# A transformer block on one core: a third score bank, one up bank, an earlier start of the weights, and a new order within each step

## The edit

The scores get three banks: the large half of a pair alternates between two, the small half has one, with the maxima in its upper columns, and the two halves are awaited separately. The up product has one bank for it. Four feed-forwards instead of six come ahead, from step -16, and the later ones start at step 10. GpSimd computes the shift of a norm. The weights load in halves on two queues; their sums and maxima over the partitions are made by products with ones and a turn on TensorE instead of reductions on GpSimd; ScalarE makes the high part of the attention's weights. The order within a step is new on every engine.

```diff
-FIRST_FFN = -15
-AHEAD = 6
+FIRST_FFN = -16
+AHEAD = 4
 FFN2_AT = 14
-FFN1_AT = 18
+FFN1_AT = 10
...
-        up_ps = ps("up_ps", [P, 2, 512])
+        up_ps = ps("up_ps", [P, 512])
...
-        score_ps = ps("score_ps", [P, 2, 512])
+        score_ps = ps("score_ps", [P, 3, 512])
...
-        neg_max = score_ps[:, 1, 2 * P:2 * P + 4]
+        neg_max = score_ps[:, 2, 2 * P:2 * P + 4]
...
             sp.dma_start(rows(0), x_dram[0]).then_inc(x_loaded[0], 16)
-            sp.dma_start(raw_up[:, :], w_up_t).then_inc(up_loaded, 16)
-            sp.dma_start(raw_down[:, :], w_down_t).then_inc(down_loaded, 16)
+            sp.dma_start(raw_up[:, 0:HID], w_up_t[:, 0:HID]).then_inc(up_loaded, 16)
+            sp.dma_start(raw_gate[:, 0:HID], w_gate_t[:, 0:HID]).then_inc(gate_loaded, 16)
             sp.dma_start(rows(1), x_dram[1]).then_inc(x_loaded[1], 16)
+            sp.dma_start(raw_down[:, 0:HID], w_down_t[:, 0:HID]).then_inc(down_loaded, 16)
+            sp.dma_start(raw_w[:, 0, :, :], wqkvo[:, 0, :, :]).then_inc(w_loaded, 16)
...
-                pe.wait_ge(exp_done[0], n)
+                if n >= 2:
+
+                    pe.wait_ge(exp_done[0], n - 1)
+                masked_scores(score_ps[:, n % 2, :].rearrange("p (j n) -> p j n", j=2), q_stk[:, b % 2, s, P:2 * P],
+                              k_pad[:, b % 2, 2 * s:2 * s + 2, :]).then_inc(scores_done[0], 1)
...
+            def scores_0(n):
...
                 pe.wait_ge(exp_done[1], n)
+                masked_scores(score_ps[:, 2, 0:2 * P].rearrange("p (j n) -> p j n", j=2), q_stk[:, b % 2, s, 0:P],
+                              k_pad[:, b % 2, 2 * s:2 * s + 2, 0:P]).then_inc(scores_done[1], 1)
...
-                if n >= 2:
-                    pe.wait_ge(silu_done, n - 1)
-                hidden_units(up_ps[:, n % 2, :], tern_up, f, b, r).then_inc(up_done, 1)
+                pe.wait_ge(silu_done, n)
+                hidden_units(up_ps[:, :], tern_up, f, b, r).then_inc(up_done, 1)
...
                 else:
+                    for n in pair_of(g, 0):
+                        scores_1(n)
+                    for n in pair_of(g, 0):
+                        scores_0(n)
                     for n in pair_of(g, 3):
                         product_v(n)
-                    for n in pair_of(g, 0):
-                        scores(n)
...
+            def sum_weight(n):
+
+                pe.wait_ge(abs_done, n + 1)
+                pe.matmul(weight_sums[n], ones, abs_sum[:, n:n + 1], start=True, stop=True).then_inc(sums_done, 1)
...
+            def turn_maxima():
+                pe.wait_ge(wmax_done, 1)
+                pe.transpose(w_max_row, w_max[:, :], ident_f[:, :]).then_inc(wmax_turned, 1)
...
+                else:
+                    for name, b in uses_of(g, "a"):
+                        misc(name, b)
+                    for n in pair_of(g, 1):
+                        prob_hi(n)
                     for b, tile in events(g, ROPE_HI):
                         rope_hi(b, tile)
                     for n in round_numbers(g, 0):
-                        hidden_hi(n)
...
+                        tanh(n)
                     for k, b in norms(g, "apply"):
                         norm_apply(k, b)
...
+                    for n in pair_of(g, 0):
+                        exps(n, 0)
                     for name, b in uses_of(g, "b"):
                         misc(name, b)
                     for n in pair_of(g, 0):
-                        exps(n, 0)
+                        exps(n, 1)
                     for n in round_numbers(g, 0):
                         hidden_hi(n)
...
             def exp_biases(n):
-                dve.wait_ge(max_done, n + 1)
-                dve.tensor_scalar(exp_bias[:, :], neg_max, exp_scale[:, :], None, ALU.mult).then_inc(bias_done, 1)
+                dve.wait_ge(max_done, 2 * (n + 1))
+                dve.tensor_scalar(exp_bias[:, n % 2, :], neg_max[:, :], exp_scale[:, :], None, ALU.mult).then_inc(bias_done, 1)
...
+            def norm_shift(k, b):
+
+                pool.wait_ge(rstd_done[k], b + 1)
+                for tile in range(NT):
+                    s = pool.tensor_scalar(shift[k][:, tile:tile + 1], mv[k][:, tile, 0:1], rstd[k][:, tile:tile + 1], -1.0,
+                                           ALU.mult, ALU.mult)
+                s.then_inc(shift_done[k], 1)
```

More of the change, by code:

```diff
@@ L62 @@
 PAIRS = NBATCH * SLOTS
-FIRST_FFN = -15
-AHEAD = 6
+FIRST_FFN = -16
+AHEAD = 4
 FFN2_AT = 14
-FFN1_AT = 18
+FFN1_AT = 10
 PT_BUFS = 2
-MAXIMA_AT = FIRST_FFN + 3
-ALL_MAXIMA_AT = FIRST_FFN + 3
-POWERS_AT = FIRST_FFN + 4
+SUM_UP_AT = FIRST_FFN - 4
+SUM_GATE_AT = FIRST_FFN + 0
+SUM_DOWN_AT = FIRST_FFN + 0
+SPLIT_HI_AT = FIRST_FFN + 4
+TERN_DOWN_AT = FIRST_FFN + 1
+MAXIMA_AT = FIRST_FFN + 0
+TOPS_AT = FIRST_FFN + 2
+POWERS_AT = FIRST_FFN + 3
+SPLIT_LO_AT = FIRST_FFN + 8
+CASTS_AT = FIRST_FFN + 4
+PE_DOWN_AT = FIRST_FFN + 1
+PE_TURN_AT = FIRST_FFN + 2
+PE_SPREAD_AT = FIRST_FFN + 3
 def plan_rounds():
@@ L101 @@
 NORM_LEAD = {
-    1: {"stats": 4, "mean": 4, "var": 2, "power": 2, "shift": 1, "apply": 1},
-    2: {"stats": 2, "mean": 2, "var": 2, "power": 2, "shift": 1, "apply": 1},
-    3: {"stats": 2, "mean": 2, "var": 2, "power": 1, "shift": 0, "apply": 0},
+    1: {"stats": 4, "mean": 4, "var": 4, "power": 2, "shift": 2, "apply": 1},
+    2: {"stats": 2, "mean": 2, "var": 2, "power": 2, "shift": 2, "apply": 1},
+    3: {"stats": 1, "mean": 1, "var": 1, "power": 1, "shift": 1, "apply": 0},
 }
@@ L110 @@
 ROPE_ADD = {-7: 0, -6: 1}
[L111 removed]
+ROPE_HI = {-5: 0, -4: 1}
 ROW_LO = {-5: 0, -3: 1}
@@ L158, in uses_of, with run_slots @@
     return MISC_AT.get((slot, place), [])
-def run_slots(engine_slot, before={}):
+def run_slots(engine_slot, before=()):
     for g in range(FIRST_SLOT, LAST_SLOT + 1):
-        if g in before:
-            before[g]()
+        for at, part in before:
+            if at == g:
+                part()
         engine_slot(g)
@@ L391, in three, with masked_scores, scores_1 @@
                 return [(a_hi, b_hi), (a_hi, b_lo), (a_lo, b_hi)]
-            def scores(n):
+            def masked_scores(dst, q, k):
+                pe.matmul(dst[:, :, -P:], ident_b[:, :], mask_b[:, :].rearrange("p (j n) -> p j n", j=2),
+                          start=True, stop=False, skip_group_check=True)
+                return pe.matmul(dst, q, k, start=False, stop=True, skip_group_check=True)
+            def scores_1(n):
                 b, s = divmod(n, SLOTS)
@@ L399, in scores @@
                         pe.wait_ge(stk_loaded[tile], 32 * (b + 1))
-                q = q_stk[:, b % 2, s, :]
-                k = k_pad[:, b % 2, 2 * s:2 * s + 2, :]
-                pe.wait_ge(exp_done[0], n)
[L404 to L407, removed]
-                pe.wait_ge(exp_done[1], n)
[L410 to L414, removed]
+                if n >= 2:
[3 more added lines that the diff above has]
+            def scores_0(n):
+                b, s = divmod(n, SLOTS)
+                if s == 0:
+                    pe.wait_ge(stk_loaded[0], 32 * (b + 1))
+                pe.wait_ge(exp_done[1], n)
+                masked_scores(score_ps[:, 2, 0:2 * P].rearrange("p (j n) -> p j n", j=2), q_stk[:, b % 2, s, 0:P],
+                              k_pad[:, b % 2, 2 * s:2 * s + 2, 0:P]).then_inc(scores_done[1], 1)
             def product_v(n):
@@ L518, in slot @@
                 if g < 0:
+                    for name, b in uses_of(g, "a"):
[4 more added lines that the diff above has]
+                        scores_0(n)
                     for r in round_of(g, 0):
                         up(*r)
-                    for n in pair_of(g, 0):
-                        scores(n)
-                    for name, b in uses_of(g, "a"):
+                    for r in round_of(g, 0):
+                        gate(*r)
+                    for name, b in uses_of(g, "b"):
                         misc(name, b)
+                    for r in round_of(g, 1):
+                        down(*r)
                     for n in pair_of(g, 3):
                         product_v(n)
[L527 to L532, removed]
-                else:
+                else:
+                    for n in pair_of(g, 0):
+                        scores_1(n)
+                    for n in pair_of(g, 0):
+                        scores_0(n)
                     for n in pair_of(g, 3):
                         product_v(n)
-                    for n in pair_of(g, 0):
-                        scores(n)
                     for name, b in uses_of(g, "a"):
@@ L547, in slot, with sum_up_gate, sum_down, spread_maxima @@
                         down(*r)
+            def sum_weight(n):
+                pe.wait_ge(abs_done, n + 1)
+                pe.matmul(weight_sums[n], ones, abs_sum[:, n:n + 1], start=True, stop=True).then_inc(sums_done, 1)
+            def sum_up_gate():
+                pe.wait_ge(ones_done, 1)
+                sum_weight(0)
+                sum_weight(1)
+            def sum_down():
```

(128 more changed lines are left out.)

130 lines of the change are left out of this document (63 added, 67 removed).

## The program it belongs to

```python
def ternary_quant(w):
    scale = jnp.mean(jnp.abs(w)) + EPS
    return jnp.clip(jnp.round(w / scale), -1.0, 1.0) * scale

def ffn(x, W_up, W_gate, W_down):            # 256 -> 1024 -> 256
    wu, wg, wd = ternary_quant(W_up), ternary_quant(W_gate), ternary_quant(W_down)
    up, gate = jnp.einsum('bsd,ed->bse', x, wu), jnp.einsum('bsd,ed->bse', x, wg)
    return jnp.einsum('bse,de->bsd', jax.nn.silu(up) * gate, wd)

def attention(x, wq, wk, wv, wo):            # 16 heads of 16, causal
    q, k = apply_rope((x @ wq).reshape(B, S, H, D)), apply_rope((x @ wk).reshape(B, S, H, D))
    v = (x @ wv).reshape(B, S, H, D)
    scores = jnp.einsum('bqhd,bkhd->bhqk', q, k) / math.sqrt(D) + causal
    return jnp.einsum('bhqk,bkhd->bqhd', softmax(scores), v).reshape(B, S, E) @ wo

x = x + 0.5 * ffn(layernorm(x), W_up, W_gate, W_down)
x = x + attention(layernorm(x), wq, wk, wv, wo)
x = x + 0.5 * ffn(layernorm(x), W_up, W_gate, W_down)
```

## Where the time went without the edit

| what | before |
|---|---|
| median of 3 runs (lowest, highest) | 773.08 us (772.38, 777.07) |
| profiled execution, its span | 772.13 us, 770.0 us |
| TensorE, weight loads | 622.2 us (81%), 471.1 us (61%) |
| VectorE, ScalarE, GpSimd | 611.8 (79%), 598.4 (78%), 504.8 us (66%) |
| granted TensorE clock, mean | 0.952 |
| large maxima (one per pair) begun in 400 to 500 us | 20 |
| the same in 600 to 640 us, with 4 silu | 9 |
| VectorE's shift of a norm, 200 to 600 us | 29 times, mean 777 ns |

### Its profile

How to read it: one execution, slowest core, us unless ns; L and a number is a source line. 1 busy time by engine, 2 the same in 40 slices (tenths; PEclk the granted TensorE clock), 3 DMA queues, 4 the chain that set the end, 5 groups by cost and what they waited for, 6 DMA issues and landing times. The chain is left out here.

```text
span 770.0 us, 16604 instructions
## 1 busy us (share of the span) xinstructions
PE 622.2 (81%) x5952; PEld 471.1 (61%) x5952; DVE 611.8 (79%) x1542; ACT 598.4 (78%) x1175; POOL 504.8 (66%) x440
## 2 busy tenths in 40 slices
PE   0548888768989898989898998989899696868756
PEld 0336666546767676767676776767676364646444
DVE  1857777878889998889898988888889686867643
ACT  4124578878988989888989888889899787879732
POOL 1112758766868787877868786868687767676522
PEclk9979999989999999999999999999999898989798
DMA  8500317674766666574839393947667777776520
GB/s 337 163 1 1 71 34 123 129 160 84 138 117 125 124 125 137 111 138 88 167 69 183 72 179 66 167 93 143 115 123 135 144 125 133 129 139 132 107 56 14
DMA packets 310994, 90.42 MB, mean 117 GB/s; under 512 B 301696, under 2 KB 310144, under 8 KB 310400
## 3 DMA queue, kind: packets, MB, share of 16 engines
q1 hardware_dynamic: 310336, 87.06, 58.4%
q10 hardware_dynamic: 576, 2.29, 0.8%
HBM read 9.63 MB, written 4.19 MB: 18 GB/s over the span
## 5 line engine op out<-in xcount | busy, mean ns | idle before, releaser
L1008 POOL TENSOR_TENSOR hid_l<-hid,hid_h 128x512 f16<-128x512 f32 x128 | 148.8, 1163 | 138.3 <-ACT hid_h L635 131.5
L615 ACT ACTIVATE prob<-score_ps,exp_bias,exp_scale 128x256 f32<-128x256 f32 (+1 forms) x512 | 223.9, 511 | 8.5 <-DVE exp_bias L868 8.3
L1003 POOL TENSOR_TENSOR prob_hl<-prob,prob_hl 128x768 f16<-128x768 f32 x128 | 210.7, 1646 | 26.5 <-ACT prob_hl L626 26.5
L386 PE MATMUL down_ps<-tern_down,hid_h 128*128 128x256 f16 x512 | 120.5, 275 | 22.9 <-POOL hid_l L1008 18.8
L386 PE MATMUL up_ps<-xt_hi,tern_up 128*128 128x256 f16 x512 | 128.2, 287 | 7.8 <-DVE tern_up L716 5.7
L386 PE MATMUL up_ps<-xt_lo,tern_up 128*128 128x256 f16 x512 | 127.6, 286 | 0.0
L386 PE MATMUL gate_ps<-xt_hi,tern_gate 128*128 128x256 f16 x512 | 122.7, 279 | 2.2 <-DVE tern_gate L716 1.8
L386 PE MATMUL gate_ps<-xt_lo,tern_gate 128*128 128x256 f16 x512 | 122.2, 278 | 0.0
L386 PE MATMUL down_ps<-tern_down,hid_l 128*128 128x256 f16 x512 | 120.2, 275 | 0.0
L630 ACT ACTIVATE tanh_b<-up_ps,tanh_scale 128x512 f32<-128x512 f32 x128 | 87.2, 681 | 39.7 <-PE up_ps L386 37.8
L895 DVE SCALAR_TENSOR_TENSOR silu_b<-tanh_b,up_ps 128x512 f32<-128x512 f32 x128 | 87.4, 683 | 34.4 <-ACT tanh_b L630 34.3
(11 more groups left out here) (95 smaller groups left out, 1335.9 us busy)
## 6 DMA issues: line engine op xcount, KB each, us to landing
xs<-x SPq DMA_DIRECT2D x16, 256.0 KB, 2.9
out<-xs SPq DMA_DIRECT2D x16, 256.0 KB, 3.0
raw_w<-prob_hl SPq DMA_TRANSPOSE x128, 3.8
raw_gate<-w_gate_t ACTq DMA_DIRECT2D x1, 1024.0 KB, 7.9
raw_up<-w_up_t SPq DMA_DIRECT2D x1, 1024.0 KB, 8.0
raw_down<-w_down_t SPq DMA_DIRECT2D x1, 1024.0 KB, 10.6
raw_w<-wqkvo ACTq DMA_DIRECT2D x1, 1024.0 KB, 13.2
cos<-rope_cos SPq DMA_DIRECT2D x1, 512.0 KB, 14.3
```

Of the source, the lines that this page charges most:

```text
L386: mm = pe.matmul(dst, lhs, rhs, start=flags and n == 0, stop=n == len(pairs) - 1, skip_group_check=True)
L615: e = act.activation(prob[:, n % 2, at + j * width:at + (j + 1) * width], score_ps[:, 1 - tile, j * width:(j + 1) * width], ACT.Exp, bias= ...
L1003: pool.tensor_tensor(prob_hl[:, n % 2, 1, :], prob[:, n % 2, :], prob_hl[:, n % 2, 0, :], ALU.subtract).then_inc(prob_l_done, 1)
L1008: pool.tensor_tensor(hid_l[:, n % 2, :, :].rearrange("p m n -> p (m n)"), hid[:, n % 2, :], hid_h[:, n % 2, :, :].rearrange("p m n -> p (m ...
```

## Timing with the edit

Run time went down by 4.2%.

| what | before | with the change |
|---|---|---|
| median, on the same chip (lowest, highest) | 774.48 us (772.38, 777.07) | 741.52 us (739.0, 744.89) |
| ratio to before, 95% interval | | 0.9576 [0.9524, 0.9627] |
| profiled execution, its span | 772.13 us, 770.0 us | 739.0 us, 737.2 us |
| granted TensorE clock, mean | 0.952 | 0.959 |
| first large maximum begins | 100.25 us | 87.92 us |

The lower rows come from VectorE's timeline: a step lasts from the start of its large maximum to the start of the next one's, and the eight steady steps are an eighth of the time from the 21st maximum to the 85th. The span fell by 32.8 us: 12.3 at the start, 105.5 x 0.123 = 13.0 in steps with a round, 21.5 x 0.339 = 7.3 in steps without one; the rest, under half a microsecond, is the changed count of steps and the tail.

A forecast was written before the change was run, and what follows sets the result against it. It took steps as about 4.5 us of work on each of TensorE, VectorE and ScalarE, plus half a microsecond of hand-overs, with TensorE's 4.5 us staying. Sum: 773 - 23 - 9 - 15 = 726 us, 8 times in 10 between 700 and 754.

The forecast's parts named there:

- The start: Before the first large maximum: it should come near 85 us instead of 100.25 us, a gain of 15 us.
- The halved loads and separate sums: At the start: with TensorE's short reductions, tern_up comes at about 16 us, tern_down at 28 instead of 34.
- The stall behind GpSimd's reduction: At the start: VectorE loses 5.7 us near 58 us, and this stall goes with the change.
- Steps with a round: Where pair and feed-forward round meet: 5.0 us falls to 4.75 to 4.8; 106 steps x 0.22, about 23 us.
- The shift: Norm's shift moved to GpSimd: takes 777 ns x 3 per batch from VectorE, 0.29 us per step, only some on the path.
- Steps without a round: Steps without a feed-forward round, at 4.4 us with engines less full: 22 x 0.4 give 9 us.
- The way to a slower kernel: One up bank waits for silu: 106 steps stretch from 5.0 to 5.3 us, about 790 us; slower by over 1% 0.07.

## Looking back

### Why the prediction was right, and which terms were mis-sized

The kernel went from 774.48 to 741.52 us where 726 was forecast: faster, as said, and within the stated 700 to 754 us. The forecast was a sum of 15 us at the start, 23 us in steps with a feed-forward round and 9 us in steps without one, 47 us together. The spans show 12.3, 13.0 and 7.3 us.

**The main cause.** Two things made the kernel faster. At the start, GpSimd's reduction over the partitions, in which it made no low hidden part for about 12.9 us, was taken off the path: with only the maxima of the attention's weights put back on GpSimd the kernel took 752.1 us, 10.6 us more, and the first large maximum of the scores came 9.6 us later. In the steps, the new order of every engine, with the new schedule of the feed-forwards, and the second bank for large scores together shortened eight steady steps from 40.86 to 39.62 us. The engines' work stayed nearly equal; ScalarE's idle time fell from 4.4 to 3.3 us of eight steps and VectorE's from 4.3 to 3.3. No single part that was tried carries it: with one large bank in the new order the kernel took 823.9 us, and with the three banks in the old order 773.1 us, as before.

**The start, 15 us forecast, 12.3 measured.** The parts were the right ones, their sizes were not, and they do not add up to 15: weights 7.0 us earlier and a stall of 5.7 us gone, less 3.7 us for the one more round ahead of the first pair (16 silu come before it instead of 15), make 9 us. That the sum came near is partly luck. The halved loads and separate sums were to bring the first ternary weights to about 16 us and the last to 28; they ended at 16.88 + 2.35 = 19.2 and at 28.78 + 3.12 = 31.9 us, from 22.95 and 34.2. The stall behind GpSimd's reduction, which the forecast knew by 5.7 us of VectorE's idle time, was worth more: with the reduction put back the first large maximum came 9.6 us later.

**Steps with a round, 23 us forecast, 13.0 measured: the term that was mis-sized.** It held that TensorE's waits for the exponentials, about half a microsecond a step, were on the path and that a second large bank would take the longer of them away. But 22.1 of the 33.9 us that it added up (200 to 520 us) were weight loads waiting for the small bank, which stays single; products waited for the large bank for 11.8 us, 0.18 us a step. In the old order the second bank took nothing off: TensorE waited for the one small bank instead, 41.3 us of weight loads in 320 us. Taking the small exponentials first, so that this bank came free early, halved that wait and left the kernel at 775.5 us. So TensorE's wait by itself did not set the steps. That hand-overs between three engines, each about 90% busy and working in a fixed order, set them fits the runs; none shows it by itself.

**The shift, 0.29 us a step on VectorE, counted as partly on the path.** The shift of a norm left VectorE and its time did not. In the new order another short operation of a norm, the variance's scaling, falls on GpSimd's operations and takes 1001 ns instead of 163: VectorE spends 24.0 us of 320 on it, against 22.8 us on shift and variance before. With the shift put back on VectorE the kernel took 743.9 us, so that the move is worth about 2.4 us, within the spread of the runs. With the variance moved to GpSimd too, it took 723.7 us and a step with a round 4.740 us instead of 4.886: the time that the shift was to free was still spent on VectorE, in the other operation.

**Steps without a round, 9 us forecast, 7.3 measured.** The forecast was near, at 0.339 us a step instead of 0.4, and partly by luck: both its ends were too short, 4.4 us by a count of nine maxima in 40 us where these steps took 4.615 us, and so 4.0 us where they take 4.276. One large bank in the new order raised these steps to 4.862 us, above the 4.615 of before, and three banks in the old order left them at 4.629, so they too need both.

**The way to a slower kernel** was a loop of up, tanh, silu and the next up through the one remaining up bank. It did not bind: TensorE's products waited for silu 3.7 us in 320, eight times.

**What stays open.** Of the 123 ns that a step with a round lost, the earlier projection, the later copies of the rotated rows and the shift on GpSimd gave 65 ns in the old order, and the kernel lost them again in a start that came 9.4 us later. With the projection and the copies back at their old steps in the changed kernel, nothing changed (741.8 us): ScalarE's wait for rotated rows came back with 9.4 us in 320, and VectorE's variance went back to 169 ns. So a short variance alone does not make a faster kernel either. Which piece of the new sequences gives the rest was not separated further, and the new schedule of the feed-forwards, four ahead and the later ones from step 10, was not tried apart from them.

### What to carry to other kernels

When three engines are each 90% busy and work in fixed orders, a wait that one of them shows need not be what its removal gains: buffer, order and spacing may have to be changed together, and a part tried alone can read as no change, or as the sum of a gain in the steps and a loss at the start. Read the length of a step from a repeated marker instruction as well as the total. When a short operation is moved off an engine, look afterwards which other short operation of that engine has grown.

### What the runs showed of the hardware

A VectorE operation of two elements a partition can last until GpSimd's running operation ends. GpSimd's and VectorE's timelines of the changed kernel (start, duration, operation):

```profile
304.26 1.66 POOL L1082 TENSOR_TENSOR prob_hl<-prob,prob_hl 128x768 f16<-128x768 f32 x1
```

```profile
304.41 1.53 DVE L878 TENSOR_SCALAR var_s<-mv 128x2 f32<-128x2 f32 x1
```

The first ends at 305.92 us, the second at 305.94. In the kernel before the same operation took 0.16 us at 300.38 us, in an idle time of GpSimd of 1.81 us that lasted until 300.62. The shift of that kernel was held likewise: it ended at 302.44 us, as GpSimd's low hidden part ended at 302.43. GpSimd's and VectorE's timelines of the kernel before (idle before in brackets):

```profile
300.62 0.69 POOL L977 TENSOR_TENSOR rstd<-var_s,minus_half 128x2 f32<-128x2 f32 x1 [1.81 <-DVE var_s L805]
301.27 1.16 POOL L1008 TENSOR_TENSOR hid_l<-hid,hid_h 128x512 f16<-128x512 f32 x1
```

```profile
300.38 0.16 DVE L805 TENSOR_SCALAR var_s<-mv 128x2 f32<-128x2 f32 x1
...
301.34 1.10 DVE L811 SCALAR_TENSOR_TENSOR shift<-mv,rstd 128x2 f32<-128x2 f32 x1 [0.72 <-POOL rstd L977]
```

The Trainium skill, "SBUF — State Buffer", section "Who interferes with whom", states that VectorE and GpSimd share a pair of ports which one instruction holds for its whole length, and that a tensor_scalar in a two-port mode, or a VectorE instruction with two SBUF inputs against a GpSimd one that reads SBUF, waits for it. The traces agree, with 1.53 us and 1.10 us for what is otherwise about 0.16 us: the shift has two SBUF inputs against an operation of GpSimd that reads SBUF, and the scaling is a tensor_scalar from SBUF to SBUF, of which no trace here shows the mode. Moving the scaling to GpSimd, where it took 191 ns, gained 17.8 us.

With the maxima of the attention's weights put back on it, GpSimd's reduction over the partitions cost about 12.9 us of its time (5.68 us idle ahead, 6.81 us behind, 0.39 us on record), standing between ordinary operations. In the kernel before the same reduction showed 5.92 and 6.82 us:

```profile
47.74 0.39 POOL L1045 PARTITION_ALL_REDUCE w_max_all<-w_max  x1 [5.92 <-issue]
54.95 2.26 POOL L1008 TENSOR_TENSOR hid_l<-hid,hid_h 128x512 f16<-128x512 f32 x2 [6.82 <-issue]
```

What fills those times the profile doesn't show.

TensorE's granted clock fell in the changed kernel where steps have no rounds, just behind the start (stretch, us, PE, PEld, DVE, ACT, POOL, clock):

```profile
100.00:140.00 40.00, 27.13 (x239) 17.25 (x240) 27.63 (x78) 31.16 (x65) 27.56 (x27) 0.74 0.72 134
```

0.74 is a mean of the two levels, 1.2 and 2.4 GHz, in a stretch in which TensorE was busy 27.13 of 40 us; where it was busy about 36 of 40, from 140 to 220 us, it stood at 1.00. Before the change these 40 us held rounds, with 34.97 us busy and 0.96.
